# A state-space scan whose input products move to GpSimd and whose decays move to PSUM

**Profile.** How to read it: one execution, slowest core, us unless ns; L and a number is a source line. 1 busy time by engine, 2 the same in 40 slices (tenths; PEclk the granted TensorE clock), 3 DMA queues, 4 the chain that set the end, 5 groups by cost and what they waited for, 6 DMA issues and landing times. The chain is left out here.

```text
span 2833.3 us, 20673 instructions
## 1 busy us (share of the span) xinstructions
PE 2471.3 (87%) x6116; PEld 1071.5 (38%) x6116; DVE 2183.7 (77%) x2352; ACT 810.4 (29%) x1138; POOL 45.7 (2%) x32
## 2 busy tenths in 40 slices
PE   6776899889988988988998896798899999798999
PEld 2322433433343333333334332234344444343443
DVE  2898999899899989989989998995445999753000
ACT  2432432432342243243233323231132000120121
POOL 0000000000000000000000000000000000320000
PEclk8888899999999989999999997998999999999999
DMA  4000000000000000000000000000100000448231
GB/s 160 30 0 0 30 1 0 30 0 0 15 15 0 0 30 0 0 20 11 0 6 24 0 0 0 0 0 0 38 0 1 0 0 0 175 165 317 77 108 52
DMA packets 30190, 92.71 MB, mean 33 GB/s; under 512 B 6096, under 2 KB 17160, under 8 KB 23200
## 3 DMA queue, kind: packets, MB, share of 16 engines
q1 hardware_dynamic: 25264, 65.67, 6.8%
q10 hardware_dynamic: 2304, 16.78, 1.4%
q0 software_dynamic: 2544, 9.44, 0.9%
HBM read 67.76 MB, written 24.12 MB: 32 GB/s over the span
## 5 line engine op out<-in xcount | busy, mean ns | idle before, releaser
L719 DVE TENSOR_TENSOR_SCAN scan_region<-scan_region 128x512 f32<-128x512 f32 x512 | 599.0, 1211 | 13.8 <-ACT scan_region L366 0.9
L427 PE MATMUL ps<-scan_region,ident 128*128 128x512 f32 x1024 | 535.7, 649 | 3.0 <-DVE scan_region L727 3.0
L366 ACT ACTIVATE scan_region<-delta,a_neg 128x512 f32<-128x512 f32 x512 | 340.8, 713 | 618.8 <-DVE scan_region L719 617.8
L427 PE MATMUL ps<-bc,pick_state 96*128 96x512 bf16 x512 | 207.6, 409 | 166.6 <-DVE scan_region L727 152.5
L714 DVE TENSOR_TENSOR scan_region<-du,ps 128x1024 f32<-128x1024 f32 x256 | 312.3, 1220 | 27.9 <-PE ps L427 15.8
L727 DVE TENSOR_TENSOR scan_region<-scan_region,ps 128x1024 f32<-128x1024 f32 x256 | 311.1, 1215 | 12.2 <-DVE route_region L817 3.6
L427 PEld LDWEIGHTS ps<-scan_region,ident 128*128 128x128 f32 x1024 | 214.7, 210 | 182.6 <-issue 159.2
L427 PE MATMUL ps<-mx,up_w 128*128 128x512 f32 x512 | 252.0, 615 | 11.5 <-DVE m_act L747 11.5
L427 PE MATMUL ps<-m_act,down_w 128*128 128x512 f32 x512 | 239.6, 592 | 0.3 <-DVE m_act L752 0.3
L427 PEld LDWEIGHTS ps<-bc,pick_state 96*128 96x128 bf16 x512 | 53.1, 104 | 382.8 <-DVE scan_region L727 265.2
L387 ACT ACTIVATE m_act<-ps 128x512 f32<-128x512 f32 x160 | 95.4, 596 | 310.0 <-PE ps L427 310.0
(11 more groups left out here) (206 smaller groups left out, 2624.3 us busy)
## 6 DMA issues: line engine op xcount, KB each, us to landing
tw<-in_tw_dram SPq DMA_DIRECT2D x16, 1024.0 KB, 12.7
own_w<-mixed ACTq DMA_DIRECT2D x16, 1024.0 KB, 8.2
tw<-own_w SPq DMA_DIRECT2D x16, 1024.0 KB, 7.3
x_in<-in_x_dram SPq DMA_DIRECT2D x15, 1024.0 KB, 5.0
out_dram<-x_in POOLq DMA_DIRECT2D x8, 512.0 KB, 7.7
part_w<-base_part POOLq DMA_DIRECT2D x6, 512.0 KB, 6.6
w_base<-part_w SPq DMA_DIRECT2D x48, 64.0 KB, 4.4
up_w<-in_up_dram SPq DMA_DIRECT2D x1, 2048.0 KB, 10.5
```

Of the source, the lines that this page charges most:

```text
L366: last = A.activation(dA[:, k % 2, i, :], delta[:, c, :], ACT.Exp, scale=a_neg[:, c, n:n + 1])
L427: return nc.tensor.matmul(o, w, x, start=first, stop=last)
L719: last = V.tensor_tensor_scan(hs[:, i, :], dA[:, k % 2, i, :], hs[:, i, :], 0.0, ALU.mult, ALU.add)
```

**Old kernel.**

| | before |
|---|---|
| time, median of 3 runs | 2832.26 us (2832.17 to 2837.9) |
| profiled execution, span | 2833.3 us |
| TensorE busy (matmul) | 2471.3 us, 87% |
| VectorE busy | 2183.7 us, 77% |
| ScalarE busy | 810.4 us, 29% |
| GpSimd busy | 45.7 us, 2% |
| scans on VectorE | 512 of 1211 ns |

**Computes.**

```python
conv = conv1d_depthwise(x_in, conv_w, taps=4) + conv_b        # causal, per channel
u = silu(conv)
dt_lr, Bm, Cm = split(u @ W_xproj)                            # 16, 16, 16 columns
delta = softplus(dt_lr @ W_dt + b_dt)
dA  = exp(delta[..., None] * A)                               # decay, 16 states
dBu = (delta * u)[..., None] * Bm[:, :, None, :]              # input product
h_t = dA_t * h_(t-1) + dBu_t                                  # scan over 512 tokens
y   = sum_n h * Cm + D_skip * u
out = (y * silu(z)) @ W_out
...
combine = route(x)                                            # 4 of 16 experts per token
moe = sum_e combine[:, e] * (silu(x @ up[e]) @ down[e]) + shared(x)
```

**Change tried.** The B row of each step is no longer spread by TensorE. ScalarE copies the 16 B rows out of PSUM and stores them to DRAM, SyncE loads one row per step to all partitions (four slots), and GpSimd makes the input product into one of two `hs` tiles. The combine weights of the routed experts go the same way (two slots), and GpSimd multiplies by them. The decays are written to PSUM banks 3 and 4, one tile each. The convolution reads the input projection from PSUM, one chunk after the other in steps 7 to 11. The loads of the next image's tokens (`load_x`) stand in SyncE's queue between the loads of B rows. TensorE's order within a round (`rnd`) is unchanged but for the B parts. The experts' up product uses one bank, 5.

```diff
 # SyncE
-            for b in range(1, B):
-                load_x(b, 0)
-                load_x(b, 1)
+            def load_b(b, k):
+
+                if k >= B_SLOTS:
+                    sp.wait_ge(scan_pool.sem, scan_pool.at(b, f"dBu{k - B_SLOTS}"))
+                elif b:
+                    sp.wait_ge(scan_pool.sem, scan_pool.at(b - 1, f"dBu{k - B_SLOTS + KSTEP}"))
+                if k == 0:
+                    sp.wait_ge(b_stored, 16 * (b + 1))
+                n = k % NS
+                sp.dma_start(b_wide[:, k % B_SLOTS, :], b_dram[n:n + 1, :].to_broadcast([P, S])).then_inc(b_loaded[k % B_SLOTS], 16)
...
+            COMB_FROM = TURN_AT + B_SLOTS
+            for b in range(B):
+                for k in range(KSTEP):
+                    load_b(b, k)
+                    if b + 1 < B and k == B_SLOTS:
+                        load_x(b + 1, 0)
+                    if b + 1 < B and k == B_SLOTS + 3:
+                        load_x(b + 1, 1)
+                    if b and k >= COMB_FROM:
+                        load_comb(b - 1, k - COMB_FROM)
...
 # GpSimd
+            def scan_input(b, k):
+                half = k // NS
...
+                if k >= 2:
+                    pool.wait_ge(scan_vector.sem, scan_vector.at(b, f"hC{k - 2}"))
+                pool.wait_ge(b_loaded[k % B_SLOTS], 16 * ((KSTEP // B_SLOTS) * b + k // B_SLOTS + 1))
+                G.tensor_tensor(hs[:, k % 2], du[:, 2 * half:2 * half + 2, :], spread_over(b_wide[:, k % B_SLOTS, :], 2), ALU.mult)\
+                    .then_inc(scan_pool.sem, 1)
+
+            def weigh(m, j):
+                e = j - SC
+                pool.wait_ge(expert_vector.sem, expert_vector.at(m, f"a{j}"))
+                pool.wait_ge(comb_loaded[e % COMB_SLOTS], 16 * ((E // COMB_SLOTS) * m + e // COMB_SLOTS + 1))
+                G.tensor_tensor(m_act[:, j % 2, :], m_act[:, j % 2, :], comb_wide[:, e % COMB_SLOTS, :], ALU.mult)\
+                    .then_inc(expert_pool.sem, 1)
...
 # ScalarE
             def scan_step(b, k):
                 half, n = divmod(k, NS)
-                if k <= 1:
-
-                    act.wait_ge(entry_vector.sem, entry_vector.at(b, f"delta{k}"))
-                if k >= 2:
-                    act.wait_ge(scan_vector.sem, scan_vector.at(b, f"scan{k - 2}"))
+                if k == 0 or k == NS:
+
+                    act.wait_ge(entry_vector.sem, entry_vector.at(b, f"delta{half}"))
                 for i in range(2):
                     c = 2 * half + i
-                    last = A.activation(dA[:, k % 2, i, :], delta[:, c, :], ACT.Exp, scale=a_neg[:, c, n:n + 1])
-                last.then_inc(scan_scalar.sem, 1)
+                    if k:
+
+                        act.wait_ge(scan_vector.sem, scan_vector.at(b, f"scan{k - 1}{i}"))
+                    A.activation(ps[:, 3 + i, :], delta[:, c, :], ACT.Exp, scale=a_neg[:, c, n:n + 1]).then_inc(scan_scalar.sem, 1)
...
                     if before:
-                        route(b - 1, k)
                         if 0 <= k - 1 - MOE_AT < MOE:
                             expert_step(b - 1, k - 1 - MOE_AT)
+                        route(b - 1, k)
...
 # TensorE
             def front(n, at):
                 half = XC // 2
 
-                if at <= 4:
+                if at <= 2:
                     hi = at > 0
-                    first, end = (at - 1, at) if hi else (0, half)
+                    first, end = (2 * at - 2, 2 * at) if hi else (0, half)
                     if not first:
                         pe.wait_ge(x_loaded[hi], n * 16 + 16)
...
             def expert_down(m, j):
-                pe.wait_ge(expert_vector.sem, expert_vector.at(m, f"c{j}" if j >= SC else f"a{j}"))
+                if j >= SC:
+                    pe.wait_ge(expert_pool.sem, expert_pool.at(m, f"c{j}"))
+                else:
+                    pe.wait_ge(expert_vector.sem, expert_vector.at(m, f"a{j}"))
...
 # VectorE
             def scan_first(b, k):
-                half = k // NS
-                dve.wait_ge(scan_tensor.sem, scan_tensor.at(b, f"B{k}"))
...
-                V.tensor_tensor(hs, du[:, 2 * half:2 * half + 2, :], spread_over(ps[:, 2, :], 2), ALU.mult)\
-                    .then_inc(scan_vector.sem, 1)
-                dve.wait_ge(scan_scalar.sem, scan_scalar.at(b, f"dA{k}"))
-                dve.wait_ge(scan_vector.sem, scan_vector.at(b, f"dBu{k}"))
+                dve.wait_ge(scan_pool.sem, scan_pool.at(b, f"dBu{k}"))
                 for i in range(2):
-                    last = V.tensor_tensor_scan(hs[:, i, :], dA[:, k % 2, i, :], hs[:, i, :], 0.0, ALU.mult, ALU.add)
-                last.then_inc(scan_vector.sem, 1)
+                    dve.wait_ge(scan_scalar.sem, scan_scalar.at(b, f"dA{k}{i}"))
+                    V.tensor_tensor_scan(hs[:, k % 2, i, :], ps[:, 3 + i, :], hs[:, k % 2, i, :], 0.0, ALU.mult, ALU.add)\
+                        .then_inc(scan_vector.sem, 1)
...
             def expert_step(m, j):
                 dve.wait_ge(expert_scalar.sem, expert_scalar.at(m, f"th{j}"))
-                V.scalar_tensor_tensor(m_act[:, j % 2, :], m_act[:, j % 2, :], 1.0, ps[:, 4, :], ALU.add, ALU.mult)\
+                V.scalar_tensor_tensor(m_act[:, j % 2, :], m_act[:, j % 2, :], 1.0, ps[:, UP_BANK, :], ALU.add, ALU.mult)\
                     .then_inc(expert_vector.sem, 1)
-                if j >= SC:
-                    dve.wait_ge(expert_tensor.sem, expert_tensor.at(m, f"cb{j}"))
-                    dve.wait_ge(expert_vector.sem, expert_vector.at(m, f"a{j}"))
-                    V.tensor_tensor(m_act[:, j % 2, :], m_act[:, j % 2, :], ps[:, 5, :], ALU.mult).then_inc(expert_vector.sem, 1)
```

More of the change, by code:

```diff
@@ L21 @@
 TAPS = 4
+B_SLOTS = 4
+COMB_SLOTS = 2
 E = 16
@@ L175, in mamba_and_experts @@
     dtl = view(4608, S)
[L177 to L182, removed]
+    xc = sb("xc", [P, HC, S])[:]
+    view = viewer(sb("route_region", [P, 1412]))
     r_sq = view(0, HC, S)
+    sq = view(0, HC, S)
     c_gt = view(0, 2, E * E)
@@ L218, in mamba_and_experts @@
                         + ["proj"])
-    scan_scalar = Steps(sem("scan_scalar"), [f"dA{k}" for k in range(KSTEP)])
+    scan_scalar = Steps(sem("scan_scalar"), [f"dA{k}{i}" for k in range(KSTEP) for i in range(2)])
+    scan_pool = Steps(sem("scan_pool"), [f"dBu{k}" for k in range(KSTEP)])
     scan_vector = Steps(sem("scan_vector"), [n for k in range(KSTEP) for n in
-                                             [f"dBu{k}", f"scan{k}"] + (["skip0", "gated0"] if k == NS else []) + [f"hC{k}"]]
+                                             [f"scan{k}0", f"scan{k}1"] + (["skip0", "gated0"] if k == NS else []) + [f"hC{k}"]]
                         + ["skip1", "gated1", "res"])
+    b_stored, comb_stored = sem("b_stored"), sem("comb_stored")
+    b_loaded = [sem(f"b_loaded{i}") for i in range(B_SLOTS)]
+    comb_loaded = [sem(f"comb_loaded{i}") for i in range(COMB_SLOTS)]
     route_tensor = Steps(sem("route_tensor"), ["mean", "var", "inv", "gate", "turn"])
-    route_scalar = Steps(sem("route_scalar"), ["sq", "std", "e", "comb_t"])
+    route_scalar = Steps(sem("route_scalar"), ["sq", "std", "e", "comb_row"])
     route_vector = Steps(sem("route_vector"), ["xc", "inv", "xn", "s1", "s", "p0", "p1", "p2", "p3", "p4", "p5", "gs", "ggt", "geq",
@@ L285, in _, with load_comb @@
                 sp.dma_start(dst, src).then_inc(experts_loaded, 16)
-            for b in range(1, B):
-                load_x(b, 0)
-                load_x(b, 1)
+            def load_b(b, k):
[7 more added lines that the diff above has]
+                sp.dma_start(b_wide[:, k % B_SLOTS, :], b_dram[n:n + 1, :].to_broadcast([P, S])).then_inc(b_loaded[k % B_SLOTS], 16)
+            def load_comb(m, e):
+                j = SC + e
+                if e >= COMB_SLOTS:
+                    sp.wait_ge(expert_pool.sem, expert_pool.at(m, f"c{j - COMB_SLOTS}"))
+                elif m:
+                    sp.wait_ge(expert_pool.sem, expert_pool.at(m - 1, f"c{j - COMB_SLOTS + E}"))
+                if e == 0:
+                    sp.wait_ge(comb_stored, 16 * (m + 1))
+                sp.dma_start(comb_wide[:, e % COMB_SLOTS, :], comb_dram[e:e + 1, :].to_broadcast([P, S]))\
+                    .then_inc(comb_loaded[e % COMB_SLOTS], 16)
+            COMB_FROM = TURN_AT + B_SLOTS
[8 more added lines that the diff above has]
+                        load_comb(b - 1, k - COMB_FROM)
+                if b:
+                    for e in range(KSTEP - COMB_FROM, E):
+                        load_comb(b - 1, e)
+            for e in range(E):
+                load_comb(B - 1, e)
             sp.wait_ge(front_tensor.sem, front_tensor.at(B - 1, "tok"))
@@ L294, in _, with rnd @@
         def _(pool):
+            G = nc.gpsimd
+            def scan_input(b, k):
+                half = k // NS
+                if k <= 1:
+                    pool.wait_ge(entry_vector.sem, entry_vector.at(b, f"{'du0' if k == 0 else 'delta1'}"))
+                if k == NS:
```

(125 more changed lines are left out.)

149 lines of the change are left out of this document (50 added, 99 removed).

**After the run.** New time over old: 1.0175, so slower.

The changed kernel takes 2884.35 us in the median of four runs (2880.46 to 2886.01), against 2835.08 us for the kernel before on the same chip: 1.0175 times as long, with a 95% interval of 1.016 to 1.019. It is slower by 1.75%: clear of the spread of the runs, and less than 2%. The profiled execution spans 2884.0 us, against 2833.3 before.

What follows compares the result with a forecast made beforehand. VectorE was taken to bound the scan rounds, PE and ScalarE waiting for it. Per round -50 + 28 + 30 and a few us, about +13 in six rounds, -15 first, -20 last, near +45 to +60: 2885 us, range 2800 to 2950.

Steps and rivals of the forecast that it cites:

- the two big waits in the sum: VectorE's wait for Exp and Tanh in expert steps, 28 us a round, and TensorE's late token loads, about 30.
- the same: The case that the changed kernel takes the same time as the kernel before; chance 0.05.
- About 50 us a round leave VectorE: Input products (1.22 us in 32 scan steps) and combine products (0.69 us for 16 experts) move from VectorE to GpSimd.
- The load waits cost about 30 us a round, seven times: Next token tile's loads queue behind B rows of steps 4 and 7: first half some 15 us late, second 12 to 18.
- VectorE waits 1.4 us for decay and tanh in each expert step, 28 us a round: In 20 expert steps VectorE, its scans done, waits for one Exp and one Tanh, 0.71 + 0.60 us, and semaphores.
- A few us for the longer entry and bunched convolutions: Small addition to the round's sum, a few us, for a longer entry and convolutions standing together.
- Moving the convolution changes only its place: The moved convolution was claimed to change only where it stands; no time was given for it.
- About +13 in each of six full rounds, -15 in the first, -20 in the last: The net change forecast by round, near +45 to +60 us in all.
- The way to be faster that the prediction named: Load waits overlap with work queued elsewhere, costing 12 us a round, end at 2770 us; chance of faster 0.2.

**Why the prediction was right.**

The time was forecast at 2885 us, and 2884.35 us was measured; the main cause was the one forecast. What makes the kernel slower is the place of the next image's two token loads in SyncE's queue, as the prediction said: they stand behind loads of B rows that wait for input products, while TensorE needs them at the beginning of the round. With these loads alone issued earlier the changed kernel took 2675.8 us, 208.5 us less, and was faster than the kernel before by 158.5 (2834.3 us in the runs beside it); with the same two loads made late in the kernel before, and nothing else, that kernel took 2996.4 us, 162 us more. Without the late loads the change is a gain of 5.5%.

That the time was met to within a microsecond is luck: one of the two big waits in the sum was wrongly taken for a cost, the start was left out (+6.4 us), and the parts of the sum miss by up to 12 us in both directions. Its chances do not fit its own time either: 2885 us lies 1.9% above the kernel before, the measured time 1.75%, so that by a border of 2% both are "the same", to which it gave 0.05.

Point by point:

- *About 50 us a round leave VectorE.* Right: its busy time fell from 2183.7 to 1776.8 us, 406.9 us or 50.9 for each of eight rounds. GpSimd kept up, as forecast, with 2.35 us (median) for an input product (forecast 2.1, from 2.0 ns an element) and 1.27 for a combine product (forecast 1.0); the scans waited 18.4 us for it in all.
- *The load waits cost about 30 us a round, seven times.* Right in size: 208.5 / 7 = 29.8. The split was near too: about 15 us forecast for the first half of the tokens, 16.8 measured in one round as VectorE's wait for the routing's means, which stand behind it in TensorE's order; 12 to 18 forecast for the second half, 13.8 measured at the C row of step 2. The load itself took 7.0 us to land, not the 5.0 of before, and 5.2 with the loads early.
- *VectorE waits 1.4 us for decay and tanh in each expert step, 28 us a round.* Right as a wait (1.27 us in most steps; 168.8 us over six rounds, 28.1 a round), wrong as a cost: this is the step of the prediction that failed. It took the wait for time lost. With the tanh issued ahead of the decays only 23 us of some 178 came back, because TensorE needs 5.37 us for an expert step whatever ScalarE does, and the step of the changed kernel was 5.34. With the tanh ahead and half of TensorE's sums over states left out as well, the step fell to 4.51. The prediction had TensorE waiting for VectorE and no line for its work in the expert steps, though it was busy there for 86.0 of 93 us before the change. Its sum survived by luck: the two limits lie so close that either gives the same step. The expert step could not return all that left VectorE, for two reasons of equal size, and it named one.
- *A few us for the longer entry and bunched convolutions.* Part of it is a wait of 7.2 us a round for the deviation of the routing, which no line of the prediction had; it stayed when the loads were moved. With the waits as they stand in VectorE's rows it closes the sum without the late loads: -50.9 + 28.1 + 7.2 = -15.6 us a round, where 14.2 less than before was measured (223.5 against 237.7).
- *Moving the convolution changes only its place.* The place may matter. In the round of image 5 all twelve operations of the convolution on VectorE, 8.9 us, lie after the first expert before the change and ahead of it after, and after the first expert the changed kernel's VectorE idles 27.1 of 107.9 us. What they would cost if left there was not tried.
- *About +13 in each of six full rounds, -15 in the first, -20 in the last.* Measured: +15.0, -14.0, and -31.8 for the last round with all that follows it, 29.4 of it in the round itself; why that is more than the forecast 20 is open. The start, which the prediction left out, cost +6.4: 6.4 - 14.0 + 90.1 - 31.8 = 50.7. The -15 of the first round is not the sum of the prediction's own terms: without experts its 39 us of input products less and 30 us of load waits more leave about -9, before the few us for the entry.

The way to be faster that the prediction named, load waits of only 12 us a round, did not come about: VectorE had nothing queued that could fill them, since the C rows of steps 0 and 2 and the means of the routing, which it needs next, all stand behind the token projection in TensorE's order.

**What to carry to other kernels.**

When a new stream of small transfers is put into an engine's queue, look at what stood in that queue before: each transfer behind a wait inherits the wait, and here two loads that had been issued a round ahead were thereby tied to products of their own round, at 29.8 us a round, more than the change gained there. A wait that a profile row shows is not yet a cost: ask which other engine would set the step if the wait were gone, and add up that engine's work in one step before counting the wait. And a transfer that comes late can hide a missing order: by the code, only the late load kept the token projection from writing two PSUM banks whose dt results VectorE had still to read.

**What the runs showed of the hardware.**

- In this kernel GpSimd's input products are slowed by VectorE operations that read two tiles from SBUF and are under way when the product begins. Of the 256 products 16 took 3.1 to 3.3 us, two a round, and these are the ones that began while VectorE made `delta` or `du`; all others took 2.33 to 2.36. In the changed kernel the product beside `du` took 3.26 us, the next one, beside scans that read the decays from PSUM, 2.34:

```profile
1070.42 1.22 DVE L776 TENSOR_TENSOR du<-delta,u 128x1024 f32<-128x1024 f32 x1
1070.58 3.26 POOL L346 TENSOR_TENSOR scan_region<-du,b_wide 128x1024 f32<-128x1024 f32 x1 [19.39 <-DVE scan_region L790]
...
1075.06 2.33 DVE L782 TENSOR_TENSOR_SCAN scan_region<-ps,scan_region 128x512 f32<-128x512 f32 x2
1075.22 2.34 POOL L346 TENSOR_TENSOR scan_region<-du,b_wide 128x1024 f32<-128x1024 f32 x1 [1.38 <-DVE scan_region L790]
```

  The product is 0.92 us longer than its neighbour, and `du` still had 1070.42 + 1.22 - 1070.58 = 1.06 us to run when it began. The Trainium skill, "SBUF — State Buffer", section "SBUF: two separate sides", says that VectorE with two SBUF inputs and a GpSimd operation that reads SBUF lock a shared pair of ports for a whole instruction. The trace agrees. The products beside scans alone, which now read the decays from PSUM, are among the fast ones, and the scans took 1207 ns in the mean, against 1211 before.
- GpSimd takes 2.35 us for the product of 1024 elements that took VectorE 1.22, 1.93 times as long. The Trainium skill, "GPSIMD Engine Reference", section "Elementwise — side-by-side cycle accounting", gives 1.96 for an addition of 2048; the trace agrees.
- Writing the decays to PSUM costs ScalarE no more than SBUF: 690 ns in the mean, against 713.
- TensorE came back slower from a long wait. In the 55 us of one round with both load waits, from the first scan to the C row of step 4, its granted clock was 0.76 in the mean, a mixture of its two levels (1.2 and 2.4 GHz); with the loads early the same work took 25.5 us at 0.93. The eight matmul records after its 12.43 us wait for the second half of the tokens span 5.66 us, the next eight 3.68.
- One row of 2 KB spread by DMA over 128 partitions (256 KB written) landed 3.4 us after its issue in the median, and the four slots hid it: no wait for a B row shows among GpSimd's waits.
